# Placing all work of a recommendation kernel by a model of VectorE's backlog instead of by counts

## The diff under test

The plan made in the source now places everything in one list of jobs per step: turns, pieces of the top layers, bursts of sums, the transpose of the fourth chunk. The fixed burst every four near steps is gone: a burst may be put off, up to the 8 product buffers, and is placed where the simulated VectorE is behind TensorE (behind = dve - pe) and the products are done. Pieces and turns are placed by the same backlog and by how late they are. Which kind of step comes next (near, cross, mirror) goes by which is most overdue and can start without a wait for its buffer. ScalarE's and VectorE's sums of cross products get places of their own; VectorE's reductions stand ahead of a step where they fit before its matmuls end. The durations of the simulation are changed too. The matmuls, multiplications and copies themselves are the same.

```diff
+LATE_SEGS = 12
...
+AHEAD = 3
...
-    return EARLY_SEGS if t == LAST and k < EARLY else ACT_SEGS
+    return ACT_SEGS if t < LAST else EARLY_SEGS if k < EARLY else LATE_SEGS
+
+
+def TURN_BY(t, i):
+
+    return PAIRS * (t + (i + 8) / STEPS[t]) + 2
...
+    def change(to):
+        nonlocal pe, kind
+        if kind != to:
+            pe += {"x": 0.16, "z": 0.12}.get(to, 0.2)
+        kind = to
...
+    def take(wide):
+
+        nonlocal act, side
+        act = max(act, pe + 0.1) + 0.2 + wide / 1200
+        side = act + 0.1
...
-        turns.setdefault(where, []).append(g)
-        pe = max(pe, landed[g]) + 0.25 + 0.46 * WIDE[g // PAIRS] / BANK
-        act = max(act, pe) + 0.2 + WIDE[g // PAIRS] / 1200
+        jobs.setdefault(where, []).append(("turn", g))
+        pe = max(pe, landed[g] + 0.1, side)
+        change("x")
+        pe += 0.112 * SUBS[g // PAIRS]
+        take(WIDE[g // PAIRS])
...
-    def sum_up(where, most):
+    def sum_act(where, part, most):
         nonlocal act
-        while to_sum and (len(to_sum) > most or max(act, to_sum[0][2]) < pe):
-            t, k, done = to_sum.pop(0)
-            act = max(act, done + 0.1) + 0.245 * act_segs(t, k)
-            acc_done.append(act)
-            sums.setdefault(where, []).append((t, k))
+        while for_act and (len(for_act) > most or max(act, for_act[0][2]) < pe):
+            t, k, done = for_act.pop(0)
+            act = max(act, done + 0.1) + 0.241 * act_segs(t, k) + 0.05
+            act_done.append(act)
+            act_sums.setdefault(where + (part,), []).append((t, k))
+
+    def sum_dve(where, most, until):
+        nonlocal dve
+        while for_dve:
+            t, k = for_dve[0]
+            cost = (64 * (SEGS - act_segs(t, k)) + 60) / 960
+            if len(for_dve) <= most and dve + cost > until:
+                break
+            dve += cost
+            dve_sums.setdefault(where, []).append(for_dve.pop(0))
+
+    def sums(where):
+        nonlocal pe, bursts
+        t = max(v for v in range(BLOCKS) if NSTART[v] <= BURST * bursts)
+        b = bursts - NSTART[t] // BURST
+        if CHUNK_END[t][1] == 2 * b:
+
+            sum_act(where, 0, sum(c >= (t, (8 - KEPT) * SUBS[t]) for c in [c[:2] for c in for_act]))
+            sum_dve(where, sum(c >= (t, (8 - KEPT) * SUBS[t]) for c in for_dve), 0)
+            pe += 0.9
+        jobs.setdefault(where, []).append(("sums", (t, b)))
+        pe = max(pe, near_done[BURST * bursts + 3] + 0.1)
+        change("z")
+        pe += 1.706 * WIDE[t] / BANK
+        bursts += 1
+        if 2 * b + 2 in CHUNK_END[t]:
+            take(WIDE[t])
...
-            nonlocal pe, act
-            pieces.setdefault(where, []).append(todo.pop(0))
-            pe += max(3.412 * WIDE[t - 1] / PARTS[t - 1] / BANK, 1.5) + 0.4
-            act = max(act, pe) + 0.2 + WIDE[t - 1] / PARTS[t - 1] / 1200
+            nonlocal pe
+            o, h = todo.pop(0)
+            jobs.setdefault(where, []).append(("piece", (t - 1, o, h)))
+            pe = max(pe, side)
+            change("top")
+            pe += max(3.43 * WIDE[t - 1] / PARTS[t - 1] / BANK, 1.5) if o < MLPS - 1 else 0.43
+            take(WIDE[t - 1] / PARTS[t - 1])
...
         def may_turn():
             g = len(turned)
-            if g >= BLOCKS * PAIRS:
+            if g >= BLOCKS * PAIRS or g // PAIRS > t + 1 or pe < landed[g] + AHEAD:
                 return False
-
-            ahead = 1 if t < 2 else 7
-            if g // PAIRS == t:
-                return pe > landed[g] + ahead
             n = g % PAIRS
-            free = near > last_near[n]
-            return g // PAIRS == t + 1 and free and (n < KEPT or far >= (n - KEPT + 1) * SUBS[t]) \
-                and len(here) > last.get(n, 0) + 3 and pe > landed[g] + ahead
+            return g // PAIRS == t or near > last_near[n] and len(here) > last.get(n, 0) + 3 \
+                and (n < KEPT or far >= (n - KEPT + 1) * SUBS[t])
...
-            since += 1
-            sum_up((t, i), CSLOTS)
-            done = len(PIECES[t - 1]) - len(todo)
-            if t < LAST and since == 5 and crossed and todo and near // BURST > spread * done:
-                make((t, i, 1))
-
-            if t == LAST and since == 2 and may_turn():
-                turn((t, i, 1))
-            elif t == LAST and since > 2 and crossed and todo and                     (i - MIRROR_FROM // 2) * len(PIECES[t - 1]) > done * (STEPS[t] - MIRROR_FROM // 2 - 6):
-                make((t, i, 1))
-                since = 0
+            if t == LAST and i == STEPS[t] - 2:
+                jobs.setdefault(where, []).append(("second", 0))
+                change("x")
+                pe = max(pe, folded[-1], side) + 0.45
+                take(WIDE[t])
...
+            while True:
+                behind = dve - pe
+                pending = NSTART[t] + near - BURST * bursts
+                may_sum = pending >= BURST and near_done[BURST * bursts + 3] < pe + 0.3
+
+                late = pending - 5 if may_sum and t else -9
+                made = len(PIECES[t - 1]) - len(todo)
+                slow = (i + 4) * (len(PIECES[t - 1]) + 0.5) / STEPS[t] - made if todo and crossed and side <= pe else -9
+                if pending >= PSLOTS and can_near or late >= 0 and behind > 2.2 - 0.5 * late and late >= slow:
+                    if may_turn() and side <= pe:
+                        turn(where)
+                    sums(where)
+                elif not crossed and bursts >= NSTART[t] // BURST and side <= pe \
+                        and len(act_done) >= CSTART[t] and act_done[CSTART[t] - 1] < pe:
+
+                    sum_dve(where, sum(c[0] == t for c in for_dve), 0)
+                    jobs.setdefault(where, []).append(("fourth", t - 1))
+                    change("x")
+                    pe += 0.112 * SUBS[t - 1]
+                    take(WIDE[t - 1])
+                    crossed = True
+                elif slow > 0 and behind > 2.2 - 0.7 * slow or slow > 2:
+                    make(where)
+                elif may_turn() and side <= pe and behind > 1.5 and len(turned) < TURN_BY(t, i):
+                    turn(where)
+                else:
+                    break
+            sum_act(where, 1, CSLOTS)
             u = len(left_done)
-            if u >= RING:
-                pe = max(pe, left_done[u - RING])
-            if can_near and not (can_far and due) and not can_mirror:
+            change("prod")
+            if u >= RING and left_done[u - RING] + 0.1 > pe:
+                pe = left_done[u - RING] + 0.2
+
+            start, k = max(dve, pe + 0.96), CSTART[t] + far
+            choice = [(near_by - near, "near")] if can_near else []
+            if can_far and (k < CSLOTS or len(act_done) > k - CSLOTS and act_done[k - CSLOTS] + 0.1 <= start):
+                choice.append((far_by - far, "far"))
+            if can_mirror and (mirror < MSLOTS or folded[(mirror - MSLOTS) // 2] + 0.1 <= start):
+                choice.append((mirror_by - mirror, "mirror"))
+            what = max(choice)[1] if choice else "far" if can_far else "mirror"
...
                 here.append(near)
-                m, n = NEAR[p]
                 for k in range(4 * n, 4 * n + 4) if m is None else (m, n):
                     last[k] = i
                 near += 1
-                pe += 0.853 * WIDE[t] / BANK
-                dve = max(dve, pe + 0.2) + (2 * WIDE[t] + 150) / 960
-            elif can_mirror and not (can_far and due):
+                pe = max(pe, ready_x[t * PAIRS + (n if m is not None else 4 * n + 3)]) \
+                    + max(0.858 * WIDE[t] / BANK, 0.43)
+                sum_dve(where, CSLOTS, pe + 0.1)
+                dve = max(dve, pe + 0.1) + (2 * WIDE[t] + 66) / 960
+                near_done.append(dve)
+            elif what == "mirror":
...
-            if here[-1] >= NEARS[t] or near % BURST:
-                continue
-            b = near // BURST - 1
-            since = 0
-            dve += reduce
-            waiting, reduce = 0, 0
-            if may_turn():
-                turn((t, i, 2))
-            if b == 0:
-                sum_up((t, i), 0)
-            pe += 1.706 * WIDE[t if b else max(t - 1, 0)] / BANK + 0.38
-            if not crossed:
-                cross[t, i, 3] = True
-                crossed = True
-                pe += 0.7
+            left_done.append(dve)
         assert not todo
-    sum_up((BLOCKS, 0), 0)
-    return order, turns, pieces, cross, sums
...
+            def burst(t, b):
+                for r in range(2 * b, 2 * b + 2):
+                    reduce(t, r)
...
-                for r in range(ROUNDS[t] - BURST // 2, ROUNDS[t]):
-                    reduce(t, r)
+                for b in range(SUMMED_AHEAD - NSTART[t] // BURST, BURSTS[t]):
+                    burst(t, b)
...
-                    for place in range(2):
-                        serve((t, i, place))
+                    serve((t, i))
                     if k >= NEARS[t] + CROSSES[t]:
```

(218 more changed lines are left out.)

5 lines of the change are left out of this document (2 added, 3 removed).

## The computation

```python
def _L0_rec_ref(x, W):                       # x: (2048, 32, 64), W: (496, 64, 64)
    idx_i, idx_j = np.triu_indices(F, k=1)   # F = 32, 496 pairs
    xi = x[:, idx_i, :]
    xj = x[:, idx_j, :]
    left = jnp.einsum('bpd,pde->bpe', xi, W)
    out = jnp.sum(left * xj, axis=-1)
    return out
...
e = jnp.stack([tbl_0[ids[:, 0]], tbl_1[ids[:, 1]], ...], axis=1)   # 32 tables
z = _L0_rec_ref(e, L0_rec_W)
z = z.reshape(z.shape[0], -1)
h = jnp.concatenate([z, dense_ctx], axis=1)          # 496 + 16 columns
h = jnp.maximum(h @ W_top1 + b_top1, 0.0)            # 512 -> 512
h = jnp.maximum(h @ W_top2 + b_top2, 0.0)            # 512 -> 256
y = h @ W_top3                                       # 256 -> 1
return y
```

## The kernel as it stood

| what | value |
|---|---|
| median of 3 runs | 806.95 us (806.71 to 807.29) |
| the profiled execution's own time | 807.99 us |
| its span | 806.2 us |
| TensorE matmul busy (PE) | 766.1 us, 95% |
| VectorE busy (DVE) | 647.4 us, 80% |
| ScalarE busy (ACT) | 606.5 us, 75% |
| GpSimd busy (POOL) | 572.8 us, 71% |
| near matmuls (L664, L665) | 656 each, 276.5 and 276.8 us |
| cross matmuls (L678, L679) | 384 each, 207.3 and 207.9 us |
| selector matmuls (L709) | 1392, 135.4 us |
| TensorE's granted clock | 0.996 of full |

### Profiler output for the unedited kernel

The page is one execution under the profiler, slowest core; times in us unless marked ns, Lnnn a source line. Parts: engine busy times, 40 slices in busy tenths (PEclk is TensorE's granted clock), DMA queues, the critical chain, the costliest instruction groups (busy, mean ns, idle before and its releaser), DMA issues. The chain is left out here.

```text
span 806.2 us, 16169 instructions
## 1 busy us (share of the span) xinstructions
PE 766.1 (95%) x4468; PEld 320.4 (40%) x4468; DVE 647.4 (80%) x769; ACT 606.5 (75%) x4620; POOL 572.8 (71%) x628
## 2 busy tenths in 40 slices
PE   2888889999999999999999999999999999999998
PEld 1556434334433333333334443343333443334333
DVE  1677577899987778999987888888888899999950
ACT  1657395898948769998967869879795779788822
POOL 6777777777777777777777777777777727786820
PEclk9999999999999999999999999999999999999999
DMA  5861221211222121111222121111132100100010
GB/s 130 238 226 35 47 47 27 47 28 27 49 54 54 27 54 27 27 27 27 57 54 54 27 54 27 27 27 28 28 81 53 28 3 0 28 2 1 2 28 1
DMA packets 27435, 36.45 MB, mean 45 GB/s; under 512 B 10608, under 2 KB 13856, under 8 KB 27344
## 3 DMA queue, kind: packets, MB, share of 16 engines
q0 software_dynamic: 16384, 16.81, 11.5%
q1 hardware_dynamic: 10672, 18.50, 7.7%
q10 hardware_dynamic: 288, 0.10, 0.1%
HBM read 26.97 MB, written 0.01 MB: 33 GB/s over the span
## 5 line engine op out<-in xcount | busy, mean ns | idle before, releaser
L849 ACT ACTIVATE cprods<-cprods 128x64 f32<-128x64 f32 x2236 | 535.4, 244 | 26.2 <-DVE cprods L955 25.5
L849 ACT ACTIVATION_READ_ACCUMULATOR cprods<-cprods 128x1 f32 x2236 | 425.4, 190 | 0.0
L579 POOL DMA_INDIRECT raw<-in_tbl,idx x352 | 332.9, 946 | 108.2 <-issue 105.2
L946 DVE TENSOR_TENSOR prods<-left,x 128x1024 f32<-128x1024 f32 (+2 forms) x328 | 314.1, 983 | 70.4 <-PE left L665 59.2
L664 PE MATMUL left<-x,w 64*128 64x512 f32 (+2 forms) x656 | 276.5, 523 | 5.8 <-DVE cprods L955 4.6
L665 PE MATMUL left<-x,w 64*128 64x512 f32 (+2 forms) x656 | 276.8, 524 | 0.0
L955 DVE TENSOR_TENSOR cprods<-left,kept 128x1024 f32<-128x1024 f32 x192 | 233.1, 1218 | 50.6 <-PE left L679 46.0
L678 PE MATMUL left<-w,x 64*128 64x512 f32 x384 | 207.3, 624 | 8.6 <-DVE cprods L955 7.0
L679 PE MATMUL left<-w,x 64*128 64x512 f32 x384 | 207.9, 626 | 0.0
L579 POOL DMA_INDIRECT kept<-in_tbl,idx x160 | 151.5, 947 | 51.9 <-issue 48.5
L664 PEld LDWEIGHTS left<-x,w 64*128 64x128 f32 x656 | 107.1, 188 | 146.0 <-issue 71.5
(11 more groups left out here) (47 smaller groups left out, 397.0 us busy)
## 6 DMA issues: line engine op xcount, KB each, us to landing
mixed<-x SPq DMA_DIRECT2D x48, 128.0 KB
raw<-in_tbl,idx POOLq DMA_INDIRECT x352
w<-in_w_pairs SPq DMA_DIRECT2D x5, 768.0 KB, 7.2
kept<-in_tbl,idx POOLq DMA_INDIRECT x160, 2.5
mixed<-x SPq DMA_DIRECT2D x16, 96.0 KB
w<-in_w_pairs SPq DMA_DIRECT2D x2, 640.0 KB, 5.2
w<-in_w_top SPq DMA_DIRECT2D x1, 1024.0 KB
w<-in_w_pairs SPq DMA_DIRECT2D x2, 448.0 KB, 3.4
```

The costliest lines, as they stand in the source:

```text
L579: pool.indirect_dma_start(rows, None, tables[2 * n + h], bass.IndirectOffsetOnAxis(ap=idx[:, i:i + 1], axis=0),).then_inc(landed, 16)
L849: last = nc.scalar.activation(one, one, ACT.Copy, accum_out=cz[:, c:c + 1])
L946: nc.vector.tensor_tensor(prods_both(q, wide), left_both(u, wide), by, ALU.mult).then_inc(prods_ready, 1)
```

## A guess before measuring

TensorE was taken to bound the kernel: 806.95 us, less 11 us of its waits on VectorE, less 1 us from joined summing bursts, plus 2 us for imprecise backlog estimates, gives 798 us, range 788 to 808.

## Measured

Change in run time: -0.27%.

The changed kernel takes 805.14 us (median of 20 runs, 804.13 to 807.24) against 807.29 us (20 runs, 806.71 to 809.2) of the kernel before on the same chips. The ratio is 0.9973, with a 95% interval from 0.9966 to 0.9981: 0.27% faster, 2.2 us, where 9 us were forecast. The profiled executions have spans of 804.4 and 806.2 us.

What follows compares the result with a forecast made beforehand.

Steps and rivals of the forecast that it cites:

- TensorE bounds the kernel and that only its waits can be won: From 400 to 620 us TensorE is busy 219.02 of 220 us; no matmul is removed, so gain comes only from waits.
- about 22 us of waits on VectorE stood in two stretches, and half of them would come back, 11 us: From 30 to 200 and 620 to 760 us, 18 us of TensorE idle time stand for about 22; 11 return.
- the one stall taken as the measure: Between TensorE passes starting at 642.12 us and 1.57 us later: 1.15 us lost, 0.97 shown as idle, 0.18 hidden.
- the gathers bind only the first 30 us, and that this stays: The first 30 us of the kernel, bound by the gathers, were to stay as they are.
- putting sums right behind their products costs 2 us: At the summing bursts, imprecise backlog estimates start a sum before its products are there, giving 2 us back.
- The feared other side, 9 us of such waits: At 87 bursts, sums wait 0.1 us each, 9 us, against 4 us regained; near 812 us, chance 0.15 slower.
- 1 us comes from summing bursts joined in pairs or with a transpose: At TensorE's summing bursts, joining them in pairs or with a transpose was to gain another 1 us.

## Looking back

### Why the prediction was wrong

**The main cause.** The new order takes most of the hoped-for waiting on VectorE out of TensorE's path, and TensorE then runs into the gathers. Idle time ended by a gather rose from 15.8 to 22.3 us. With half of the gathers left out of every block but the first, the changed kernel took 799.68 us and the kernel before, with the same cut, 808.04 us: 8.4 us apart. With all gathers they are 2.2 us apart. Some 6 us of the gain were given back to the gathers; by an estimate from the granted clocks of all runs about 1 us of it is TensorE's clock, which was lower in the changed kernel (0.9975 of full, 0.9998 with half the gathers; 0.9984 and 0.9994 in the kernel before).

**That TensorE bounds the kernel and that only its waits can be won: right.** It ran the same 4468 matmul instructions, and from 400 to 620 us, where it was busy 219.02 of 220 us, it is busy 219.64 us. The Trainium skill, page "Perfetto Trace Analysis", section "Identifying the Most-Contended Engine", warns that matmul busy time is a bad measure of how near TensorE is to its limit. The trace agrees: TensorE shows 95% busy in both kernels, which leaves some 40 us, yet by the starts of its records some 60 us go in waits.

**That about 22 us of waits on VectorE stood in two stretches, and half of them would come back, 11 us: a little high in what came back, short in what was there.** Counted from the starts of TensorE's records over the whole execution, steps that follow a step waited 43.2 us before and 34.8 us after, 8.4 us less. The idle column hid more than the one stall taken as the measure showed, because a step that starts late by 0.1 to 0.3 us has no idle time at all in its row.

**That the gathers bind only the first 30 us, and that this stays: the step that failed.** One pair's rows need eight gathers in a block of 512 samples, and they land 10.0 us apart, 7.5 us in the block of 384. From 30 to 226 us TensorE is close behind them: the new plan has the pairs transposed 1 to 11 us after their planned landing, and by the trace it is 0 to 8 us. In the kernel before TensorE, held up by VectorE, reached nearly all transposes late enough, and after 30 us only 0.2 us of idle time ended with a gather. Made faster, it waits there for 7.0 us, and 8.3 us more than before stand ahead of the transposes when counted from starts. GpSimd's busy time of 127.72 of 170 us looks like an engine with slack, and is not: it issues a gather every 1.25 us there without a break, with a gap of 0.3 us between two.

**That putting sums right behind their products costs 2 us: too much.** Waits ahead of a burst went from 1.0 to 1.9 us. The feared other side, 9 us of such waits, did not come.

**That 1 us comes from summing bursts joined in pairs or with a transpose: it did not come.** In TensorE's records no two of the 87 bursts stand side by side in either kernel, and 53 of them come right behind a transpose, 52 before.

**What the plan got wrong.** Its gathers land about as it says (266.0 us planned, 265.1 us measured), but its TensorE is 6 us behind the real one by 257 us: a step planned for 263.8 us started at 257.6 us. Behind the first 30 us the real TensorE came to five transposes before their rows, where the plan had it 0.7 to 3.2 us behind their landing, and waited 6.6 us there. The plan puts these five directly ahead of the step that needs them, and its margin for transposes put in ahead of need has no part in it: with that margin at 7 and not 3 us from the third block on the kernel took 805.38 us, no better. Whether a truer clock would have filled these waits with other steps, or the pace of the gathers would have held TensorE up all the same, stays open; leaving half of the gathers out takes the waits away in either case.

**What was thought in between and did not hold.** Both kernels start their last step at 775.9 us, which looked as if the gain were one summing burst that no longer stands behind it. With only that burst moved, the kernel before took 807.50 us, no gain. And VectorE, busy 166.35 of the last 178 us of the blocks, looked like the pace of the end; with 13.7 us of its work there left out the kernel took 804.19 us, 1 us less.

**What stays open.** Placing sums and pieces at a modelled backlog of 1.9 and not 2.2 us made the kernel 2 us slower (807.37 us); no trace line explains all of it. How the 6 us given back divide among the second and third blocks was not tried apart; of the 7.0 us of idle time 4.3 us lie before 226 us and 2.7 us behind it.

### What to carry to other kernels

When a wait on one engine is taken off the critical engine's path, look at what lands just behind the place where it now arrives: list how long ahead of its use each transfer lands, and where that slack is smaller than the time to be won, the transfers can become the new bound. A schedule planned in the source is as good as its clock, whose error is found by laying planned and traced starts side by side; before a margin is changed, look which of the planned places it rules at all. To tell a wait that replaces another from a wait that adds to it, make the suspected supplier cheaper in the old kernel and in the new one; one of them alone would have told half.

### What the runs showed of the hardware

TensorE's granted clock fell to the lower of its two levels, 1.2 GHz, for 3.4 us at a time, 0.3 to 1.7 us after a wait of about 2 us had ended. The windows view of the changed kernel around the wait for a gather that ended at 265.09 us:

```profile
262.00:266.00 4.00, 2.18 (x12) 0.93 (x12) 3.49 (x4) 0.21 (x1) 3.08 (x4) 1.00 0.16 25
266.00:270.00 4.00, 4.00 (x12) 1.19 (x8) 2.45 (x2) 3.32 (x26) 2.91 (x4) 0.58 0.12 25
270.00:274.00 4.00, 4.00 (x28) 1.47 (x28) 2.27 (x3) 2.89 (x24) 2.96 (x4) 0.99 0.13 25
```

The granted clock is 0.58 of full from 266 to 270 us, and the passes of a step start 0.81 to 0.86 us apart and not 0.43 us. The kernel before had two such falls, at 107 us behind an idle time of 2.02 us and at 622 us behind one of 1.78 us. The changed kernel with the margin of 7 us had one at 92 us, and that with the threshold of 1.9 us one at 90 us, behind waits for a gather of 2.55 and 2.52 us. It is not the rule: in the profiled execution of the kernel without most of VectorE's reductions in the last block the clock stayed up behind a wait of 2.57 us for the same gather, and in that of the kernel with the moved closing bursts behind waits of up to 2.0 us. So a wait can cost more than its length, up to 1.7 us here if TensorE has work for the whole 3.4 us. The Trainium skill, page "TensorE: Matmul & The Clock Gate", section "HAM oscillation — how this bites in real kernels", tells of a kernel in which waits for a DMA throw TensorE back to half its clock; the traces agree in kind for three waits on a gather, of 1.82, 2.52 and 2.55 us. This belongs to the noise between executions too: in ten runs of the kernel with the moved closing bursts the mean granted clock is 0.996 to 1.0, and their times spread from 806.35 to 809.36 us.
